# Fewer, larger visits of the 32-row products in a four-layer conditioned kernel: the adapters' generator in pairs, and the attention of a tile in one place

## The chip, the cores and the metric

The kernel runs on one core of a Trainium2 chip. The metric is the device time in microseconds (us) of one execution; a measurement is the median over a few executions. TensorE is called PE in the profile, VectorE DVE, ScalarE ACT, GpSimd POOL, SyncE SP.

## The reference: what is computed

There are 32 sequences of 128 tokens with 512 features, and a vector of 128 condition features for each sequence. Four layers follow each other, all in float32:

```python
# L0: out = (layernorm(x) * weight + bias + tanh(cond @ lin_w.T + lin_b)) * weight + bias
# L1: h = x * (cond @ norm_w.T + 1) * rsqrt(mean(x*x) + eps)
#     val, gate = split(h @ up_w.T);  h = val * gelu(gate)        (2048 wide)
#     y = int8_rounded(h) @ ternary(down_w).T + x
# L2: Wd_b = Wd + 0.1 * (cond @ Wdd.T + bdd)   per sequence, 128 x 512
#     Wu_b = Wu + 0.1 * (cond @ Wdu.T + bdu)   per sequence, 512 x 128
#     x + relu(x @ Wd_b.T + bd) @ Wu_b.T + bu
# L3: x + alpha * attention(gamma * rmsnorm(x) + beta)            (16 heads of 32)
#     x + alpha * swiglu(gamma * rmsnorm(x) + beta)               (2048 wide)
```

The "adapters' generator" is the product `cond @ Wdd.T` and `cond @ Wdu.T` of L2: 32 rows (one for each sequence) by 131,072 columns, with 128 terms each.

## The kernel before

A tile is one sequence: 128 tokens. The kernel has three phases on the same engines, each with one program for each engine in a fixed order: phase A does L0 and L1 and makes all the adapters; phase B does L2 and the attention of L3; phase C does the gated layer at the end. There is no planner; what an engine does next is the order in which `body(t)` of each phase lists it, and semaphores hold an engine back until its inputs are there or a buffer is free. All DMAs but three are issued by SP, whose list is in order too: a wait in it holds back every DMA behind it.

Large products are done in three parts (`product3`, lines 136 to 138): each float32 operand is split into a high and a low part of the type float32r.

**Phase A**, `body(t)` on PE: `up(t, 0)`, a generator, `up(t, 1)`, a generator, `up(t, 2)`, the transposes of the next tile's tokens (`transpose_x`), a third generator in some tiles, `up(t, 3)`, and then `down(p)` of the tile p = t - 1: 16 bf16 products. `up(t, j)` is 24 products, 12 for the gate and 12 for the value. Each of the 64 generators (`generate`, line 686) has four products of float32 with 32 condition columns as weights and 512 columns of the generator's weights streamed; product j writes partitions 32j to 32j + 31 of one bank (`gen_bank`). `gens_of(t)` gives tiles 2 to 27 two or three generators each. The streamed data come by SP (`load_gen`, line 278: two DMAs of 512 KB into `ring`, issued when the generator before has finished with `ring`). ACT empties the bank into `stage` (`gen_out`, line 416), and after each second generator SP writes `stage` to HBM (`flush`, line 287: four DMAs of 128 KB in runs of 128 bytes). `stage` has two buffers, `ring` and `gen_bank` one each.

The tokens of tile t are loaded into `x_t` (two buffers), normalized there by DVE (`layer_norm`), and POOL writes them, scaled by `w2` (line 373), into `x0` (four buffers), which holds the residual until `store` (line 299) writes it out.

**Phase B** is a pipeline over tiles n = t + 1, t, v = t - 1 and w = t - 2. The attention of a tile goes in four chunks c of four heads: `scores(v, c)` on PE, `shift` on DVE (subtracts the maximum, into `shifted`), `exp` on ACT (into `prob`), `sums` on DVE, `normalize` on POOL (line 876), `prob_transpose` on PE (line 1129), `prob_out` on ACT (into `prob_t`, line 928), and `attend` on PE (line 1167): four products of float32, one for each head, with 32 columns of `v_s` as weights and 128 columns streamed, each into its own 32 partitions. `prob` and `prob_t` have two buffers each, by c modulo 2. So `attend(w, 2)` and `attend(w, 3)` stand behind `scores(v, 1)`, and `attend(v, 0)` and `attend(v, 1)` behind the transposes of `x_n` and ahead of `scores(v, 3)`. When all four chunks of w are there, ACT and DVE split the result into `o_hi` and `o_lo`, and `project(3, w)` follows, then DVE's `y_alpha` (line 1116) and POOL's `x3` (line 902). The last seven tiles of phase B are interleaved with the start of phase C.

In the profile a float32 product has two records, one of float32r or bf16 has one; records of one line that follow each other are shown as one row.

Of the kernel before, what the change touches and what calls it, by code (L numbers as in the profile page):

```python
# [23 lines left out]
P = 128  # L24
NT = 32
# [165 lines left out]
def gens_of(t):  # L191

    def first(tile):
        return min(GENS, max(0, tile - FIRST_GEN_TILE) * 5 // 2)

    return list(range(first(t.i), first(t.i + 1)))


def phase_a(nc, sem, g, a, sb, block):
# [13 lines left out]
    ones = Plan(nc, sb.at - D * 4, "a_early")("ones", [P, P])  # L213
# [11 lines left out]
    assert sb.at <= nc.sbuf_usable_end - 16384  # L225
    g.late_at = (nc.sbuf_usable_end - 16384) // 32 * 32
    sb.at = g.late_at
    down_raw = [Plan(nc, sb.at + k * 8192, "a_early")(f"down_raw{k}", [P, Q // C, D]) for k in range(2)]
    ring = sb("ring", [P, 2 * GK, P])
    stage = [sb(f"stage{i}", [P, GI, 2 * FLUSH * GK]) for i in range(2)]  # L230
# [7 lines left out]
    tr_bank, gate_bank, val_bank, gen_bank, y_bank = bank[0], bank[1:3], bank[3:5], bank[6], bank[7]  # L238
# [26 lines left out]
    @block.sync  # L265
    def _(sp):
        def load_x(t):
            sp.dma_start(x_t[t.slot(2)][:, :], a["x"][t.i, :, :]).then_inc(s_x[t.slot(2)], 16)

        def load_down(k, done):  # L270
            sp.dma_start(down_raw[k % 2][:, :, :], a["down_t"][:, k * Q // C:(k + 1) * Q // C, :]).then_inc(done, 16)

        def load_gen(i):
            if i:
                sp.wait_ge(s_gen, i)
            for n in range(2):
                at = i % 8 * 2 * GK + n * GK
                sp.dma_start(ring[:, n * GK:(n + 1) * GK, :], a["gen_t"][i // 8, :, at:at + GK, :])\
                    .then_inc(s_ring[n], 16)

        def flush(n):
            sp.wait_ge(s_gen_out, FLUSH * (n + 1))
            wide = 2 * FLUSH * GK
            per = P // wide
            at = n // per * P + n % per * wide
            for j in range(4):
                sp.dma_start(g.gen_dram[:, j * GI:(j + 1) * GI, at:at + wide],
                             stage[n % 2][j * NT:(j + 1) * NT, :, :]).then_inc(s_gen_stored[n % 2], 16)
# [12 lines left out]
        def body(t):  # L301
            n = t + 2
            if n.exists:
                wait(sp, s["x0"], t, 1, 1)
                load_x(n)
                sp.dma_start(shift[n.slot(2)][:, :], g.row_dram[0, n.i, :].unsqueeze(0).to_broadcast([P, D]))\
                    .then_inc(s_shift[n.slot(2)], 16)
            transpose_h(t - 1)
            store(t - 2)
            if t.i == 0:  # L310
                for k in (2, 3):
                    sp.wait_ge(s_wsum, k - 1)
                    load_down(k, g.parts[k])
            if t.i == 1:
                for k in (0, 1):
                    sp.wait_ge(s_wq, 4 + 3 * (k + 1))
                    load_down(k, s_again[k])
                sp.wait_ge(s_wq, 4 + 3 * 3)
                load_gen(0)
            for i in gens_of(t):  # L320
                if i + 1 < GENS:
                    load_gen(i + 1)
                if i % FLUSH == FLUSH - 1:
                    flush(i // FLUSH)
# [24 lines left out]
    def _(pool):  # L349
# [12 lines left out]
        def body(t):  # L362
# [9 lines left out]
            wait_slot(pool, s_stored, t - LOOP, 1)  # L372
            nc.gpsimd.tensor_tensor(x0[t.slot(LOOP)][:, :], x_t[t.slot(2)][:, :], w2[:, :], ALU.mult)\
# [13 lines left out]
    def _(act):  # L387
# [20 lines left out]
        def gen_out(t, k):  # L408
            for i in gens_of(t)[k:k + 1]:
                n, q = divmod(i, FLUSH)  # L410
                act.wait_ge(s_gen, i + 1)
                if i == 0:
                    act.wait_ge(s_wq, W_QUANTIZED)
                if n >= 2 and q == 0:
                    act.wait_ge(s_gen_stored[n % 2], 16 * 4 * (n // 2))
                nc.scalar.activation(stage[n % 2][:, :, q * 2 * GK:(q + 1) * 2 * GK].rearrange("q i k -> q k i"),
                                     gen_bank[:, :].rearrange("q (k i) -> q k i", k=2 * GK),
                                     ACT.Copy, scale=DELTA).then_inc(s_gen_out, 1)

        def body(t):  # L420
# [3 lines left out]
            gen_out(t, 0)  # L424
# [17 lines left out]
            gen_out(t, 1)  # L442
# [14 lines left out]
            gen_out(t, 2)  # L457
            gelu_block(t, 3)

# [17 lines left out]
    def _(dve):  # L477
# [23 lines left out]
        def mean():  # L501
            dve.wait_ge(s_wtotal, 1)
            nc.vector.tensor_reduce(w_sum[:, C:C + 1], gen_bank[:, 0:C], AX.X, ALU.add).then_inc(s_wq, 1)
# [34 lines left out]
        def token_stats(t):  # L538
            wait_slot(dve, s_x, t, 1)
            nc.vector.bn_stats(stats[t.slot(LOOP)][:, 0:6], x_t[t.slot(2)][:, :]).then_inc(s["stats"], 1)  # L540

        def layer_norm(t):
            st = stats[t.slot(LOOP)]
            wait(dve, s["rstd0"], t, 1, 1)
            nc.vector.tensor_scalar(x_t[t.slot(2)][:, :], x_t[t.slot(2)][:, :], st[:, 6:7], st[:, 9:10],
                                    ALU.subtract, ALU.mult).then_inc(s["xhat"], 1)
# [95 lines left out]
    def _(pe):  # L642
# [36 lines left out]
        def generate(t, k):  # L679
            for i in gens_of(t)[k:k + 1]:  # L680
                for n in range(2):
                    pe.wait_ge(s_ring[n], 16 * (i + 1))
                if i:
                    pe.wait_ge(s_gen_out, i)
                for j in range(4):
                    done = nc.tensor.matmul(  # L686
                        gen_bank[j * NT:(j + 1) * NT, :].rearrange("b (k i) -> b k i", k=2 * GK),
                        cond[:, :], ring[:, :, j * GI:(j + 1) * GI], start=True, stop=True)
# [13 lines left out]
        def body(t):  # L702
            n, p = t + 1, t - 1
            up(t, 0)
            generate(t, 0)
            up(t, 1)
            generate(t, 1)
            if t.i == 1:
                pe.wait_ge(s_wsum, C)
                pe.wait_ge(s_const, 4)  # L710
                nc.tensor.matmul(gen_bank[:, 0:C], ones[:, :], w_sum[:, 0:C], start=True, stop=True)\
# [4 lines left out]
            generate(t, 2)  # L716
            up(t, 3)
            down(p)
# [17 lines left out]
def phase_b(nc, sem, g, a, sb, block, of_a):  # L736
# [175 lines left out]
    def _(act):  # L912
# [5 lines left out]
        def exp(t, c):  # L918
            if t.exists:
                wait(act, s["shifted"], t, C, c + 1)  # L920
                wait(act, s["probt_ps"], t, C, c - 1)
                nc.scalar.activation(prob[c % 2][:, :, :], shifted[c % 2][:, :, :], ACT.Exp).then_inc(s["prob"], 1)
# [102 lines left out]
    def _(dve):  # L1025
# [5 lines left out]
        def shift(t, c):  # L1031
            if t.exists:
# [4 lines left out]
                wait(dve, s["prob"], t, C, c - 1)  # L1037
                nc.vector.tensor_tensor(shifted[c % 2][:, :, :], score,
# [87 lines left out]
    def _(pe):  # L1126
# [30 lines left out]
        def attend(t, c):  # L1157
            if t.exists:
# [6 lines left out]
                for h in range(HC):  # L1165
                    head = slice((c * HC + h) * DH, (c * HC + h + 1) * DH)
                    last = nc.tensor.matmul(b_o[h * DH:(h + 1) * DH, c * P:(c + 1) * P], v_s[t.slot(LOOP)][:, head],  # L1167
                                            prob_t[c % 2][:, h, :], start=True, stop=True)
                last.then_inc(s["o_ps"], 1)

        def body(t, fill=lambda: None, extra=lambda i: None):
# [26 lines left out]
            attend(w, 2)  # L1198
            attend(w, 3)
# [26 lines left out]
            attend(v, 0)  # L1226
            attend(v, 1)
# [18 lines left out]
def phase_c(nc, sem, g, a, out, block, last):  # L1246
# [38 lines left out]
    s2_at = [Plan(nc, at["shifted0"], "c"), Plan(nc, at["x3_0"], "c"), Plan(nc, behind + 4096, "c")]  # L1285
# [681 lines left out]
```

## Time and profile before

| | us |
|---|---|
| median of 3 runs | 2731.06 |
| lowest, highest | 2724.83, 2731.25 |
| the profiled execution, own time | 2725.14 |
| its span, first to last instruction | 2723.3 |
| PE busy | 2616.4 (96%) |
| DVE, ACT, POOL busy | 1388.5 (51%), 1158.1 (43%), 938.2 (34%) |

Phase A ends near 975 us of the span and phase B near 1680 us. Busy time of PE is from the start of a record to its modelled end; records overlap, so the time that a piece of work takes from PE is read from the starts of the rows around it. The mean granted clock of TensorE in the execution was 0.984 of full speed.

### The profile page before, as it was taken

How to read it: one execution, taken by the hardware profiler on the slowest of the kernel's cores; microseconds unless marked ns; L12 is line 12 of the kernel's file. 1: busy time of each engine (PE TensorE's matmuls, PEld its weight loads, DVE VectorE, ACT ScalarE, POOL GpSimd, SP SyncE). 2: the span in 40 equal slices, each digit the busy share in tenths (PEclk: the TensorE clock that was granted, in tenths of full speed). 3: DMA queues.
4: the chain of work that ended last, by engine and by line, in shares of the span. 5: the costliest groups of instructions: out<-in, count | busy, mean ns of one | idle time of the engine just before them, and what ended most of it. 6: DMA issues, size and time to landing. Idle time of an engine off the chain costs nothing.

```text
span 2723.3 us, 36344 instructions
## 1 busy us (share of the span) xinstructions
PE 2616.4 (96%) x12912; PEld 1997.6 (73%) x12912; DVE 1388.5 (51%) x2147; ACT 1158.1 (43%) x2107; POOL 938.2 (34%) x913
## 2 busy tenths in 40 slices
PE   5899999999999989999999997999999999999998
PEld 4676677667667757777777775787788778877886
DVE  4643444434444467777777776445632543263225
ACT  4222222222222156666666774554454445343333
POOL 2121111111111234444444443774334233432333
PEclk7999999999999999999999998999999999999999
DMA  6456666566663241112111213665575547554643
GB/s 256 121 153 167 162 161 164 138 166 162 157 166 91 62 135 59 59 58 77 58 58 62 90 48 126 243 233 182 181 241 201 177 148 256 183 189 146 224 170 120
DMA packets 337025, 398.48 MB, mean 146 GB/s; under 512 B 215216, under 2 KB 219312, under 8 KB 334960
## 3 DMA queue, kind: packets, MB, share of 16 engines
q1 hardware_dynamic: 336480, 395.86, 46.5%
q8 instruction: 87, 1.43, 0.2%
q10 hardware_dynamic: 400, 0.72, 0.1%
q14 instruction: 58, 0.48, 0.1%
HBM read 304.04 MB, written 75.69 MB: 139 GB/s over the span
## 4 chain that ended last, share of the span: by engine, by line
PE 87%; DVE 4%; DMA 2%; ACT 2%; issue 2%; POOL 2%; SPq 1%; ACTq 0%; DVEq 0%; POOLq 0%
PE bank L1863 22%; PE bank L136 17%; PE bank L138 17%; PE bank L137 16%; PE bank L698 4%; PE bank L1129 4%; PE bank L686 2%; PE bank L1167 1%; PE bank L1189 1%; PE bank L1207 1%; DMA c_d_raw<-in_out_t 1%; DVE c_s_lo L1729 1%; DMA a_raw_up_raw<-in_up_t 1%; PE bank L676 1%; PE bank L1841 1%
## 5 line engine op out<-in xcount | busy, mean ns | idle before, releaser
L136 PE MATMUL bank<-a_up_hi,a_h_hi 128*128 128x512 f32 x1024 | 417.0, 407 | 4.9 <-DVE a_up_lo L526 2.6
L138 PE MATMUL bank<-a_up_hi,a_h_lo 128*128 128x512 f32 x1024 | 401.9, 393 | 0.0
L137 PE MATMUL bank<-a_up_lo,a_h_hi 128*128 128x512 f32 x1024 | 401.2, 392 | 0.0
L1863 PE MATMUL bank<-c_u_hi,c_w_hi 128*128 128x512 f32 x896 | 357.8, 399 | 13.2 <-ACT c_u2s L1606 6.1
L1863 PE MATMUL bank<-c_u_lo,c_w_hi 128*128 128x512 f32 x896 | 354.4, 396 | 0.0
L1863 PE MATMUL bank<-c_u_hi,c_w_lo 128*128 128x512 f32 x896 | 353.9, 395 | 0.0
L533 DVE TENSOR_TENSOR a_hidden<-bank,a_hidden 128x512 f32<-128x512 f32 x128 | 88.5, 691 | 478.6 <-PE bank L138 478.6
L136 PEld LDWEIGHTS bank<-a_up_hi,a_h_hi 128*128 128x128 f32 x1024 | 193.9, 189 | 99.5 <-issue 53.7
L405 ACT ACTIVATE a_hidden<-bank 128x512 f32<-128x512 f32 x128 | 76.5, 598 | 435.9 <-PE bank L138 428.2
L138 PEld LDWEIGHTS bank<-a_up_hi,a_h_lo 128*128 128x128 f32 x1024 | 193.6, 189 | 42.5
L1500 POOL TENSOR_TENSOR c_s<-c_s,c_g 128x512 f32<-128x512 f32 x64 | 83.0, 1296 | 407.8 <-ACT c_g L1610 407.8
L137 PEld LDWEIGHTS bank<-a_up_lo,a_h_hi 128*128 128x128 f32 x1024 | 194.1, 190 | 37.9
L876 POOL TENSOR_TENSOR b_prob<-b_prob,b_inv 128x512 f32<-128x512 f32 x128 | 135.1, 1056 | 217.8 <-DVE b_inv L1059 216.6
L1863 PEld LDWEIGHTS bank<-c_u_hi,c_w_hi 128*128 128x128 f32 x896 | 169.2, 189 | 55.5 <-ACT c_u2s L1606 7.8
L368 POOL TENSOR_TENSOR a_stats<-a_stats,keep_small 128x1 f32<-128x1 f32 x32 | 10.5, 329 | 575.3 <-DVE a_stats L580 575.2
L1863 PEld LDWEIGHTS bank<-c_u_hi,c_w_lo 128*128 128x128 f32 x896 | 169.3, 189 | 39.8
L1863 PEld LDWEIGHTS bank<-c_u_lo,c_w_hi 128*128 128x128 f32 x896 | 169.7, 189 | 38.2
L1496 POOL TENSOR_TENSOR c_d_lo<-c_d_raw,c_d_hi 128x512 fp32r<-128x512 f32 x108 | 155.1, 1437 | 113.7 <-ACT c_d_hi L1617 113.7
L136 PE MATMUL bank<-c_d_hi,c_s_hi 128*128 128x512 f32 x432 | 173.4, 401 | 15.1 <-DVE c_s_lo L1729 11.4
L138 PE MATMUL bank<-c_d_hi,c_s_lo 128*128 128x512 f32 x432 | 171.1, 396 | 0.0
L137 PE MATMUL bank<-c_d_lo,c_s_hi 128*128 128x512 f32 x432 | 171.1, 396 | 0.0
L136 PE MATMUL bank<-b_wt_hi,b_ada_hi 128*128 128x512 f32 x384 | 156.7, 408 | 1.5 <-DVE b_ada_lo L1110 1.5
(204 smaller groups left out, 5236.5 us busy)
## 6 DMA issues: line engine op xcount, KB each, us to landing
a_ring<-in_gen_t SPq DMA_DIRECT2D x128, 512.0 KB, 4.6
c_d_raw<-in_out_t SPq DMA_DIRECT2D x128, 256.0 KB, 5.9
c_w_hi<-w_dram SPq DMA_DIRECT2D x48, 512.0 KB, 3.7
c_w_lo<-w_dram SPq DMA_DIRECT2D x48, 512.0 KB, 5.4
c_w_hi<-w_dram SPq DMA_DIRECT2D x48, 384.0 KB, 4.3
c_w_lo<-w_dram SPq DMA_DIRECT2D x48, 384.0 KB, 6.2
gen_dram<-a_stage SPq DMA_DIRECT2D x128, 128.0 KB, 5.0
w_dram<-c_w_hi SPq DMA_DIRECT2D x16, 896.0 KB, 4.6
```

What stands on the lines that cost most here:

```text
L136: nc.tensor.matmul(out, a[0], b[0], start=first, stop=False)
L137: nc.tensor.matmul(out, a[0], b[1], start=False, stop=False)
L138: return nc.tensor.matmul(out, a[1], b[0], start=False, stop=last)
L405: nc.scalar.activation(hidden[:, j * 512:(j + 1) * 512], gate_bank[j % 2][:, :], ACT.Gelu)\
L533: nc.vector.tensor_tensor(part, val_bank[j % 2][:, :], part, ALU.mult).then_inc(s["hid"], 1)
L686: done = nc.tensor.matmul(gen_bank[j * NT:(j + 1) * NT, :].rearrange("b (k i) -> b k i", k=2 * GK), cond[:, :], ring[:, :, j * GI:(j + 1) ...
L698: done = nc.tensor.matmul(y_bank[:, :], hq_t[:, f, :], g.down_q[:, f, :], start=(f == 0), stop=(f == Q - 1))
L876: nc.gpsimd.tensor_tensor(prob[c % 2][:, :, :], prob[c % 2][:, :, :], inv[c % 2][:, :].unsqueeze(2).to_broadcast([P, HC, P]), ALU.mult)\
L1129: last = nc.tensor.transpose(dst[:, c * P:(c + 1) * P], src[:, c * P:(c + 1) * P], g.ident[:, :])
L1496: nc.gpsimd.tensor_tensor(d_lo[n][:, :], d_raw[n][:, :], d_hi[n][:, :].bitcast(F32), ALU.subtract).then_inc(s["d_lo"], 1)
L1500: nc.gpsimd.tensor_tensor(s2[u % Q][:, :], s2[u % Q][:, :], g2[:, :], ALU.mult).then_inc(s["s2"], 1)
L1863: done = nc.tensor.matmul(to[:, :], w[u % 2][:, m, part], x[n][:, c, :], start=first and c + i == 0, stop=c == 1 and i == 2, skip_group_ch ...
```

## The change

- Phase A: `visits_of` replaces `gens_of`: 32 visits of two generators each. A tile has one visit, and six of the tiles 2 to 27 have two. The last visit of a tile stands at the "end", behind `up(t, 3)` and ahead of `down(p)`; the other one, if any, at the "middle", behind `up(t, 1)`. The two generators of a visit write two banks (6 and 5) from two buffers of `ring`; `stage` has one buffer.
- SP loads the two rings of the next visit when the generators of this one are done, then flushes.
- The tokens are loaded into `x0` itself and normalized in place; `x_t` is gone. SP therefore waits, ahead of `load_x(t + 2)`, for the landing of `store(t - 2)`, and does it behind `transpose_h` and `store`.
- Phase B: `shift` writes `prob`, `exp` works in place, `shifted` is gone, and `prob_t` has four buffers. All four chunks of `attend(w, c)` stand behind `scores(v, 1)`.
- Phase C: only the place of a buffer changes its name.

```diff
-def gens_of(t):
+def visits_of(t, place):
...
-        return min(GENS, max(0, tile - FIRST_GEN_TILE) * 5 // 2)
...
+        return min(GENS // 2, max(0, tile - FIRST_GEN_TILE) * 5 // 4)
+    visits = list(range(first(t.i), first(t.i + 1)))
+    return {"middle": visits[:-1], "end": visits[-1:]}[place]
...
-    x_t = [sb(f"x{i}", [P, D]) for i in range(2)]
...
-    ring = sb("ring", [P, 2 * GK, P])
-    stage = [sb(f"stage{i}", [P, GI, 2 * FLUSH * GK]) for i in range(2)]
+    ring = [sb(f"ring{i}", [P, 2 * GK, P]) for i in range(2)]
+    stage = sb("stage", [P, GI, 2 * FLUSH * GK])
...
         def load_x(t):
-            sp.dma_start(x_t[t.slot(2)][:, :], a["x"][t.i, :, :]).then_inc(s_x[t.slot(2)], 16)
+            wait_slot(sp, s_stored, t - LOOP, 1)
+            sp.dma_start(x0[t.slot(LOOP)][:, :], a["x"][t.i, :, :]).then_inc(s_x[t.slot(2)], 16)
...
         def load_gen(i):
-            if i:
-                sp.wait_ge(s_gen, i)
+            if i >= 2:
+                sp.wait_ge(s_gen, i - 1)
...
             transpose_h(t - 1)
             store(t - 2)
+            if n.exists:
+                load_x(n)
...
+            for v in visits_of(t, "middle") + visits_of(t, "end"):
+                for i in (2 * v + 2, 2 * v + 3):
+                    if i < GENS:
+                        load_gen(i)
+                flush(v)
...
+        def gen_out(t, place):
+            for v in visits_of(t, place):
+                if v:
+                    act.wait_ge(s_gen_stored[(v - 1) % 2], 16 * 4 * ((v - 1) // 2 + 1))
+                for q in range(FLUSH):
+                    i = FLUSH * v + q
+                    act.wait_ge(s_gen, i + 1)
...
-            gen_out(t, 0)
...
-            gen_out(t, 1)
+            gen_out(t, "middle")
...
-            gen_out(t, 2)
             gelu_block(t, 3)
+            gen_out(t, "end")
...
+        def generate(t, place):
+            for i in (2 * v + q for v in visits_of(t, place) for q in range(2)):
+                pe.wait_ge(s_ring[i % 2], 32 * (i // 2 + 1))
+                if i >= 2:
+                    pe.wait_ge(s_gen_out, i - 1)
...
             up(t, 0)
-            generate(t, 0)
             up(t, 1)
-            generate(t, 1)
+            generate(t, "middle")
...
-            generate(t, 2)
             up(t, 3)
+            generate(t, "end")
             down(p)
...
-    shifted = [sb(f"shifted{i}", [P, HC, P]) for i in range(2)]
     prob = [sb(f"prob{i}", [P, HC, P]) for i in range(2)]
-    prob_t = [sb(f"prob_t{i}", [P, HC, P]) for i in range(2)]
+    prob_t = [sb(f"prob_t{i}", [P, HC, P]) for i in range(C)]
...
-                wait(act, s["o_ps"], t, C, c - 1)
-                nc.scalar.activation(flat(prob_t[c % 2][:, :, :]), b_probt[:, :], ACT.Copy).then_inc(s["probt"], 1)
+                wait(act, s["o_ps"], t - 1, C, c + 1)
+                nc.scalar.activation(flat(prob_t[c][:, :, :]), b_probt[:, :], ACT.Copy).then_inc(s["probt"], 1)
...
-                wait(dve, s["prob"], t, C, c - 1)
-                nc.vector.tensor_tensor(shifted[c % 2][:, :, :], score,
+                wait(dve, s["probt_ps"], t, C, c - 1)
+                nc.vector.tensor_tensor(prob[c % 2][:, :, :], score,
...
             scores(v, 1)
-            attend(w, 2)
-            attend(w, 3)
+            for c in range(C):
+                attend(w, c)
...
-            attend(v, 0)
-            attend(v, 1)
```

## Rows read from the trace of the kernel before

**Rows 1.** Busy time by engine of the whole execution.
```profile
PE 2616.4 (96%) x12912; PEld 1997.6 (73%) x12912; DVE 1388.5 (51%) x2147; ACT 1158.1 (43%) x2107; POOL 938.2 (34%) x913
```

**Rows 2.** Stretches: length, busy time (records) of each engine, clock, DMA share, GB/s.
```profile
260.00:560.00 300.00, 298.52 (x1410) 209.30 (x1409) 124.01 (x242) 77.47 (x142) 50.62 (x62) 1.00 0.62 161
...
1030.00:1550.00 520.00, 520.00 (x3332) 409.20 (x3329) 380.08 (x649) 337.88 (x650) 242.70 (x227) 1.00 0.19 64
...
1640.00:1700.00 60.00, 40.20 (x177) 28.45 (x178) 37.95 (x45) 23.64 (x32) 19.60 (x18) 0.80 0.37 127
```

**Rows 3.** PE's timeline (start, length): `down`, behind three, two, three and no generators.
```profile
537.12 3.63 PE L698 MATMUL bank<-keep_down_q,a_hq_t 128*128 128x512 bf16 x16
567.80 3.63 PE L698 MATMUL bank<-keep_down_q,a_hq_t 128*128 128x512 bf16 x16
596.00 3.63 PE L698 MATMUL bank<-keep_down_q,a_hq_t 128*128 128x512 bf16 x16
625.37 3.63 PE L698 MATMUL bank<-keep_down_q,a_hq_t 128*128 128x512 bf16 x16
...
880.59 3.63 PE L698 MATMUL bank<-keep_down_q,a_hq_t 128*128 128x512 bf16 x16
906.33 3.63 PE L698 MATMUL bank<-keep_down_q,a_hq_t 128*128 128x512 bf16 x16
```

**Rows 4.** PE's timeline around one generator, and one that waited.
```profile
315.20 0.39 PE L138 MATMUL bank<-a_up_hi,a_h_lo 128*128 128x512 f32 x1
315.51 1.06 PE L686 MATMUL bank<-a_ring,a_cond 128*32 128x512 f32 x8
...
316.85 0.39 PE L137 MATMUL bank<-a_up_lo,a_h_hi 128*128 128x512 f32 x1
...
322.48 1.06 PE L686 MATMUL bank<-a_ring,a_cond 128*32 128x512 f32 x8 [0.23 <-issue]
```

**Rows 5.** The generator's records on PE: nanoseconds, least, median, most.
```profile
L686 PE MATMUL bank<-a_ring,a_cond x512: 589/593/617, 113.2 to 842.8; 128*32 128x512 f32 x171
```

**Rows 6.** PE's timeline: transposes and product, with `attend` between and without; one chunk.
```profile
1217.34 0.66 PE L1129 MATMUL bank<-keep_ident,b_x_n 128*128 128x128 f32 x4
1217.93 0.69 PE L1167 MATMUL bank<-b_prob_t,b_v_s 128*32 128x128 f32 x16
...
1218.88 0.40 PE L137 MATMUL bank<-b_k_lo,b_q_hi 128*128 128x512 f32 x1
...
1222.58 0.60 PE L1129 MATMUL bank<-keep_ident,b_x 128*128 128x128 f32 x4
...
1223.25 0.39 PE L137 MATMUL bank<-b_k_lo,b_q_hi 128*128 128x512 f32 x1
...
1639.54 0.43 PE L1167 MATMUL bank<-b_prob_t,b_v_s 128*32 128x128 f32 x8 [0.33 <-ACT b_prob_t L928]
```

**Rows 7.** Phase B: the chain on DVE and POOL ahead of `prob_transpose(w, 3)`, and PE.
```profile
1222.35 0.69 DVE L1116 TENSOR_TENSOR b_y_alpha<-bank,b_alpha 128x512 f32<-128x512 f32 x1 [0.22 <-PE bank L138]
...
1223.12 1.30 POOL L902 TENSOR_TENSOR b_x<-b_x,b_y_alpha 128x512 f32<-128x512 f32 x1 [3.39 <-DVE b_y_alpha L1116]
1224.37 1.05 POOL L876 TENSOR_TENSOR b_prob<-b_prob,b_inv 128x512 f32<-128x512 f32 x1
...
1226.53 0.60 PE L1129 MATMUL bank<-keep_ident,b_prob 128*128 128x128 f32 x4
```

**Rows 8.** SP's timeline: the loads of `ring` behind the generator of rows 4.
```profile
316.64 0.80 SPq L278 DMA_DIRECT2D a_ring<-in_gen_t  x2
```

**Rows 9.** Line 278, the loads of `ring`: us from issue to landing.
```profile
DMA to landing us min/median/max: 3.5/4.6/6.5
```

**Rows 10.** Line 287, the DMAs of `flush`: us from issue to landing.
```profile
DMA to landing us min/median/max: 2.4/5.0/6.6
```

**Rows 11.** The end of phase B on PE: a wait, and `attend` behind it.
```profile
1669.13 1.11 PE L1129 MATMUL bank<-keep_ident,b_prob 128*128 128x128 f32 x4 [4.47 <-POOL b_prob L876]
1670.17 1.41 PE L1167 MATMUL bank<-b_prob_t,b_v_s 128*32 128x128 f32 x16
```

More of the change, by code:

```diff
@@ L237, in phase_a @@
     assert early.at <= lo_at
-    tr_bank, gate_bank, val_bank, gen_bank, y_bank = bank[0], bank[1:3], bank[3:5], bank[6], bank[7]
+    tr_bank, gate_bank, val_bank, gen_bank, y_bank = bank[0], bank[1:3], bank[3:5], (bank[6], bank[5]), bank[7]
     s_w2, s_w2_ready = sem("a_w2"), sem("a_w2_ready")
@@ L273, in load_gen @@
         def load_gen(i):
-            if i:
-                sp.wait_ge(s_gen, i)
+            if i >= 2:
+                sp.wait_ge(s_gen, i - 1)
             for n in range(2):
                 at = i % 8 * 2 * GK + n * GK
-                sp.dma_start(ring[:, n * GK:(n + 1) * GK, :], a["gen_t"][i // 8, :, at:at + GK, :])\
-                    .then_inc(s_ring[n], 16)
+                sp.dma_start(ring[i % 2][:, n * GK:(n + 1) * GK, :], a["gen_t"][i // 8, :, at:at + GK, :])\
+                    .then_inc(s_ring[i % 2], 16)
         def flush(n):
@@ L287, in flush @@
                 sp.dma_start(g.gen_dram[:, j * GI:(j + 1) * GI, at:at + wide],
-                             stage[n % 2][j * NT:(j + 1) * NT, :, :]).then_inc(s_gen_stored[n % 2], 16)
+                             stage[j * NT:(j + 1) * NT, :, :]).then_inc(s_gen_stored[n % 2], 16)
         def transpose_h(p):
@@ L304, in body @@
                 wait(sp, s["x0"], t, 1, 1)
-                load_x(n)
                 sp.dma_start(shift[n.slot(2)][:, :], g.row_dram[0, n.i, :].unsqueeze(0).to_broadcast([P, D]))\
@@ L319, in body @@
                 load_gen(0)
[L320 to L324, printed above, removed]
+                sp.wait_ge(s_wq, W_QUANTIZED)
+                load_gen(1)
+            for v in visits_of(t, "middle") + visits_of(t, "end"):
[3 more added lines that the diff above has]
+                flush(v)
         sp.dma_start(cond[:, :], a["cond_t"]).then_inc(s_cond, 16)
@@ L406, in gelu_block @@
                     .then_inc(s["gelu"], 1)
[L408 to L418, printed above, removed]
+        def gen_out(t, place):
[5 more added lines that the diff above has]
+                    act.wait_ge(s_gen, i + 1)
+                    if i == 0:
+                        act.wait_ge(s_wq, W_QUANTIZED)
+                    nc.scalar.activation(stage[:, :, q * 2 * GK:(q + 1) * 2 * GK].rearrange("q i k -> q k i"),
+                                         gen_bank[q][:, :].rearrange("q (k i) -> q k i", k=2 * GK),
+                                         ACT.Copy, scale=DELTA).then_inc(s_gen_out, 1)
         def body(t):
@@ L502, in mean @@
             dve.wait_ge(s_wtotal, 1)
-            nc.vector.tensor_reduce(w_sum[:, C:C + 1], gen_bank[:, 0:C], AX.X, ALU.add).then_inc(s_wq, 1)
+            nc.vector.tensor_reduce(w_sum[:, C:C + 1], gen_bank[0][:, 0:C], AX.X, ALU.add).then_inc(s_wq, 1)
             dve.wait_ge(s_wq, 1)
@@ L677, in transpose_x @@
             done.then_inc(s["xn_t"], 1)
[L679 to L684, printed above, removed]
+        def generate(t, place):
[3 more added lines that the diff above has]
+                    pe.wait_ge(s_gen_out, i - 1)
                 for j in range(4):
                     done = nc.tensor.matmul(
-                        gen_bank[j * NT:(j + 1) * NT, :].rearrange("b (k i) -> b k i", k=2 * GK),
-                        cond[:, :], ring[:, :, j * GI:(j + 1) * GI], start=True, stop=True)
+                        gen_bank[i % 2][j * NT:(j + 1) * NT, :].rearrange("b (k i) -> b k i", k=2 * GK),
+                        cond[:, :], ring[i % 2][:, :, j * GI:(j + 1) * GI], start=True, stop=True)
                 done.then_inc(s_gen, 1)
@@ L710, in body @@
                 pe.wait_ge(s_const, 4)
-                nc.tensor.matmul(gen_bank[:, 0:C], ones[:, :], w_sum[:, 0:C], start=True, stop=True)\
+                nc.tensor.matmul(gen_bank[0][:, 0:C], ones[:, :], w_sum[:, 0:C], start=True, stop=True)\
                     .then_inc(s_wtotal, 1)
@@ L920, in exp @@
                 wait(act, s["shifted"], t, C, c + 1)
-                wait(act, s["probt_ps"], t, C, c - 1)
-                nc.scalar.activation(prob[c % 2][:, :, :], shifted[c % 2][:, :, :], ACT.Exp).then_inc(s["prob"], 1)
+                nc.scalar.activation(prob[c % 2][:, :, :], prob[c % 2][:, :, :], ACT.Exp).then_inc(s["prob"], 1)
         def prob_out(t, c):
@@ L1167, in attend @@
                     last = nc.tensor.matmul(b_o[h * DH:(h + 1) * DH, c * P:(c + 1) * P], v_s[t.slot(LOOP)][:, head],
-                                            prob_t[c % 2][:, h, :], start=True, stop=True)
+                                            prob_t[c][:, h, :], start=True, stop=True)
                 last.then_inc(s["o_ps"], 1)
@@ L1284, in phase_c @@
     bias = [put(f"bias{i}", at[f"k_hi{i}"] + 7168, [P, D // 2]) for i in range(2)]
-    s2_at = [Plan(nc, at["shifted0"], "c"), Plan(nc, at["x3_0"], "c"), Plan(nc, behind + 4096, "c")]
+    s2_at = [Plan(nc, at["prob0"], "c"), Plan(nc, at["x3_0"], "c"), Plan(nc, behind + 4096, "c")]
     s2 = [s2_at[0 if j < 9 else 1 if j < 15 else 2](f"s2_{j}", [P, HALF]) for j in range(Q)]
```

16 lines of the change are left out of this document (7 added, 9 removed).

## The prediction

> **What bounds the kernel now.** I read the busy times of the whole execution first: PE is busy for 96% of the span, the next engine for 51% [rows 1]. Next the stretches: in the middle of phase A PE is busy for 298.5 of 300 us, in the middle of phase B for 520 of 520, at full clock, where no other engine passes 73%; only around the end of phase B does PE stand still, and there the granted clock is 0.80 [rows 2]. So time is won where PE has less to do. The number of columns that PE streams is the same after the change, so the question is what its order costs. For that I read PE's timeline by starts, since the records overlap.
>
> From one `down` to the next it is 25.74 us in a tile without generators, 28.20 with two and 29.37 with three [rows 3]. A generator thus takes (28.20 - 25.74) / 2 = 1.23 us from PE, the third one, which stands behind the transposes, 1.17. How much of that is streaming? One record lasts 0.593 us and the eight of a generator 1.06 [rows 4, 5]: the four products write to different columns of the array and run side by side, in two rounds, and the second round adds 1.06 - 0.593 = 0.47, some of it the stagger of the four starts. Two rounds without ends would be 0.86 to 0.94, so 0.29 to 0.37 of each 1.23 is paid for coming and going. At the border it shows directly: up's products start every 0.23 us, but here the last one ahead of the generator starts at 315.20, the generator 0.31 later, and the second one behind it at 316.85, so 1.65 for what would be 0.46 without it [rows 4].
>
> The Trainium skill (TensorEngine Tiling (Array Packing), Key Properties) says that the array is drained when the tiling mode changes, not when only the tile does. The rows agree with its first half: 0.3 us a visit; its second half, taken alone, would make the second generator of a visit cost its rounds only.
>
> Some tiles wait besides. The tile that ends at 567.80 took 30.68 instead of 29.37 [rows 3]. There are two such tiles, two that are 0.37 too long and one 0.09: 3.5 us in all. The place is a generator whose `ring` has just landed: in rows 4 one starts 0.23 late; the load was issued at 316.64, 5.8 us before [rows 8], and landings take up to 6.5 [rows 9].
>
> **Phase A after the change.** 64 visits of one become 32 of two. Before: 14 tiles with two generators and 12 with three, 14 x 2.46 + 12 x 3.63 = 78.0 us, and 3.5 of waits, 81.5. A pair: 1.23 for the first and the two rounds of the second, which I take at 0.87, the low end, since the second generator has its weights, its bank and its data ready: 2.10. From below 2.09, from above 2.17, and 2.29 if each generator pays its full 1.06. For the 26 pairs ahead of `down` I take 2.06: the products behind them are bf16 with a different weight load, no row shows such a border, and I bound its gain by nothing and 0.09. Sum 6 x 2.10 + 26 x 2.06 = 66.2. Gain 15.3, between 12.0 and 17.
>
> What has to keep up. The tightest stretch for `ring` is from a middle visit to the end visit of the same tile, six times. Between two neighbouring generators of one tile lie 6.97 us, 0.31 of them the wait (6.66 where none waits), so `up` is 6.66 - 1.23 = 5.43 [rows 4]; two of them and the transposes (0.67 less a product's 0.23, rows 6) are 11.3. The loads go out when a generator ends, 1.13 us after its start [rows 4, 8], so each has 2.1 + 11.3 - 1.1 = 12.3 us. In it 2 MB must land; one MB takes 4.6 and at most 6.5 [rows 9], so 9.2, at most 13.0. I count no wait. All other visits lie 15 us and more apart, and the 5 waits of before go with them. `stage` has one buffer, so ACT waits in `gen_out` for the flush before, up to 6.6 us [rows 10] behind its issue; PE needs that bank only at the next visit. Both copies of a visit now stand behind the tile's last gelu and ahead of the next tile's first, for which PE waits only at its third `up`: behind `down` and two `up`, over 14 us on [rows 3, 4].
>
> On SP `load_x(t + 2)` now waits for the landing of `store(t - 2)`; behind it wait the ring loads and the flush of this tile. Were both to take the longest landing of these rows, 6.6 [rows 10], that is 13 us in a tile of 28, and DVE wants the tokens only at the start of the next body; if this cover were gone, DVE's chain to the quantized tile would be late by what is missing, and PE behind it. Normalizing in place changes no instruction on DVE or POOL: nothing.
>
> **Phase B after the change.** With a visit of `attend` behind the transposes, the second product behind them starts 1.54 us after them; without, 0.67 [rows 6]. Of the 0.87, 0.06 is a longer record of those transposes, which stays. So 0.81 goes, and the other visit grows by two chunks: one chunk is 0.43 long, two are 0.69 at most (0.65 in the other visit) [rows 6], so 0.22 to 0.26 a chunk. Gain per tile 0.81 - 0.44 = 0.37, from 0.29 to 0.43. That happens in 30 bodies: 11.1. At the end of the phase it turns round: the last tile's chunks 0 and 1, which stood under waits for POOL, now follow its last wait, at the low clock, where 16 records take 1.41 [rows 11], about twice: 0.9 back. Net 10.2, between 7 and 13.
>
> Who loses cover? Ahead of `scores(v, 3)` PE is 0.8 us earlier, so DVE's and POOL's chain to `prob_transpose(w, 3)` has less room: POOL ends `normalize` at 1225.42 and PE comes at 1226.53 [rows 7], 1.1 of room. The chain starts with `project(3, w)` and moves along with PE, but DVE stood idle only 0.22 ahead of `y_alpha` [rows 7] and can come no more than that earlier: room left 1.1 - (0.8 - 0.2) = 0.5. The new waits of `shift` (for the transposes of chunk c - 2) and `prob_out` (for the tile before) are over before their inputs come, because PE does the two in that order. Exp in place costs the same instruction.
>
> **Sum.** 15.3 + 10.2 = 25.5 us. The profiled execution took 2725.1, so 2699.6. The median of the runs shown is 5.9 higher, which gives 2705.6; the runs lie at both ends, and I take the middle, 2702.6.
>
> **The rivals.**
> - *Packs do not join.* Each generator pays its own 1.06, and two chunks their 0.43 each: pairs cost 2.29, gain in A 81.5 - 73 = 8; in B 0.81 - 0.86, nothing. Time 2719 to 2723. Against it: two chunks back to back are 0.65 to 0.69, not 0.86 [rows 6]. The Trainium skill (TensorE: Matmul & The Clock Gate, Part 3) gives a pack's span as one product's length and some 4 ns for each further tile, which, applied to each pack alone, says the same as this rival; rows 6 disagree.
> - *POOL's chain holds phase B.* With room under 0, PE waits for `normalize` and B gives nothing: 2715. For it: 0.5 us is little. Against: the chain is moved with PE.
> - *Rings land a little late* in the six tight stretches, 13.0 against 12.3 and more with the flush: 1 to 2 us each, 6 to 12 in all: 2709 to 2715.
> - *Rings land far too late: slower.* If the two pairs and the flush share the queues so that their landings add, 6.5 + 6.5 + 6.6 = 19.6, the middle-to-end stretch waits 7.3 us six times, and the stretch from an end visit to a middle one (3.5 longer, for `down`) 3.8 six times: 67 - 25 = 42 us slower, 2745. It decides from a landing of 16.2 us. Against it: in phase A the DMA engines move 161 GB/s while busy for 0.62 of the time [rows 2], 260 GB/s when busy, by which the 2.6 MB of two pairs and a flush take 10 us.
>
> **How the numbers follow.** Chances: the forecast 0.72, within 2696 to 2711; packs do not join 0.06; POOL's chain 0.07; late rings 0.08; far too late 0.03; anything else, the half-clock stretches at the end of phase B foremost, 0.04. Range 2694 to 2716, which takes in the bounds of both terms, the place of the median and two of the rivals. A measurement tells 0.3%, 8 us, from no change. Only the first rival's upper part is within that: faster 0.91, same 0.05, slower 0.04.
>
> **What would show it.** Right: 28.2 us from one `down` to the next with one pair becomes 27.8, the tile with two visits 29.9; one row of 16 records of line 686, 1.93 long; no waits at line 686; in phase B a period of 20.55 instead of 20.92 and one row of 32 records of line 1167, about 1.1 long; idle time of PE unchanged or a little up at the end of B. Wrong: waits of line 686 for `ring`, PE waiting for line 876 in the steady part, or pairs 2.2 long. I would be wrong most likely by the size of the borders, then by the six tight stretches.

## The result: 1.1% faster, and where the time went

| | before | changed |
|---|---|---|
| median, us | 2729.36 (4 runs) | 2697.23 (4 runs) |
| lowest, highest | 2724.83, 2731.25 | 2695.88, 2698.85 |
| span of the profiled execution | 2723.3 | 2694.0 |

The ratio is 0.9890, 95% interval 0.9878 to 0.9902, so 27 to 33 us less; in the profiled executions it is 29.3. The forecast was 25.5 less and a time of 2702.6 in a range of 2694 to 2716. Sign, time and range held, and so did the mechanism in the steady tiles. The gain of phase A came out above the bounds set for it (12.0 to 17; it was 17.4), and both ends of phase B came out otherwise than written.

PE is still the bound. First part of the page, and stretches of phases A and B, of the changed kernel (columns as in [rows 1, 2]):

```profile
PE 2589.8 (96%) x12912; PEld 2007.3 (75%) x12912; DVE 1384.3 (51%) x2147; ACT 1151.1 (43%) x2107; POOL 938.8 (35%) x913
```
```profile
260.00:560.00 300.00, 300.00 (x1453) 215.47 (x1453) 130.80 (x259) 78.50 (x144) 51.70 (x62) 1.00 0.65 165
1020.00:1540.00 520.00, 520.00 (x3395) 419.58 (x3394) 383.60 (x661) 343.25 (x668) 248.95 (x233) 1.00 0.19 67
```

The number of products is the same, and 26.6 us of PE's busy time are gone; in the same 300 us of phase A there are 1453 records instead of 1410 [rows 2].

The answer to [rows 3] on PE's timeline: `down` behind one pair, two pairs, one and one.

```profile
301.52 3.63 PE L700 MATMUL bank<-keep_down_q,a_hq_t 128*128 128x512 bf16 x16
331.34 3.63 PE L700 MATMUL bank<-keep_down_q,a_hq_t 128*128 128x512 bf16 x16
359.04 3.63 PE L700 MATMUL bank<-keep_down_q,a_hq_t 128*128 128x512 bf16 x16
386.74 3.63 PE L700 MATMUL bank<-keep_down_q,a_hq_t 128*128 128x512 bf16 x16
```

A tile with one pair takes 27.70 us, one with two 29.82, one without still 25.75. So a pair ahead of `down` costs 1.95 and one at the middle 2.12; before, two generators cost 2.46 [rows 3]. All six tiles with two pairs took 29.82, and no tile waited for `ring`. The borders of both kinds of visit (answering to [rows 4]):

```profile
315.67 0.39 PE L138 MATMUL bank<-a_up_hi,a_h_lo 128*128 128x512 f32 x1
315.99 1.92 PE L688 MATMUL bank<-a_ring,a_cond 128*32 128x512 f32 x16
317.84 0.50 PE L136 MATMUL bank<-a_up_hi,a_h_hi 128*128 128x512 f32 x1
318.19 0.40 PE L137 MATMUL bank<-a_up_lo,a_h_hi 128*128 128x512 f32 x1
...
329.17 0.39 PE L138 MATMUL bank<-a_up_hi,a_h_lo 128*128 128x512 f32 x1
329.48 1.92 PE L688 MATMUL bank<-a_ring,a_cond 128*32 128x512 f32 x16
331.34 3.63 PE L700 MATMUL bank<-keep_down_q,a_hq_t 128*128 128x512 bf16 x16
```

The 16 records are 1.92 long where 8 were 1.06: the second generator adds 0.86, against the 1.23 that one alone took, so it has no border of its own (its two rounds are then 0.43 each). The way in is 0.31 to 0.32 from the last product of `up` in both. Behind the middle pair the second product of `up` comes 0.35 after the first instead of 0.23; behind the end pair `down` shows no such extra, its row is 3.63 long as ever. Nor has `down` a border that the pair could take over: in the tiles without generators it starts 0.23 after the last product of `up`, and the next `up` 3.28 after it, with a pair or without.

In phase B (answering to [rows 6]) the visit of `attend` is one row of 32 records, and nothing stands between the transposes of `x_n` and the scores:

```profile
1191.50 1.08 PE L1166 MATMUL bank<-b_prob_t,b_v_s 128*32 128x128 f32 x32
1212.05 1.08 PE L1166 MATMUL bank<-b_prob_t,b_v_s 128*32 128x128 f32 x32
```
```profile
1201.11 0.66 PE L1128 MATMUL bank<-keep_ident,b_x_n 128*128 128x128 f32 x4
1201.52 0.48 PE L136 MATMUL bank<-b_k_hi,b_q_hi 128*128 128x512 f32 x1
1201.84 0.40 PE L137 MATMUL bank<-b_k_lo,b_q_hi 128*128 128x512 f32 x1
```

The period is 20.53 (mean of 20.52 and 20.55, which alternate) instead of 20.92, from 1217.93 in [rows 6] to the same visit of the next tile:

```profile
1238.85 0.69 PE L1167 MATMUL bank<-b_prob_t,b_v_s 128*32 128x128 f32 x16
```

From transposes to second product it is 0.73 instead of 1.54, 0.81 less; the visit grew from 0.65 to 1.08, 0.43 more; net 0.38.

Where the 29.3 us of the two profiles come from, by the starts of the same instructions:

| stretch | before | changed | less |
|---|---|---|---|
| start to first `down` | 102.88 | 103.86 | -1.0 |
| to the `down` of tile 30 | 854.45 | 837.07 | 17.4 |
| to `attend` of tile 0, chunk 2 before, chunk 0 after | 62.59 | 65.78 | -3.2 |
| to the same of tile 25 | 522.91 | 513.32 | 9.6 |
| to the first product of phase C | 135.48 | 131.03 | 4.4 |
| to the end | 1044.99 | 1042.94 | 2.0 |

The last row is no part of the change: in the profiles of the ten runs below, all with the same phase C, it took 1041.0 to 1045.0. The first row scatters too (101.7 to 104.9). The steady tiles of phase B do not, but its two ends do. Six profiles have the changed phase B as it is (the changed kernel twice, and four of the experiments), two have that of before:

| | before | changed phase B |
|---|---|---|
| start of phase B | 62.6, 63.0 | 64.0 to 66.8 |
| 25 steady tiles | 522.9 | 513.3 |
| the rest up to phase C | 135.5, 134.6 | 128.4 to 132.7 |
| together | 721.0, 720.6 | 705.7 to 711.6 |

So the steady tiles' 9.6 is firm, and the start and the end are each known to two or three us only. All of phase B is worth 9 to 15 us.

### The profile page after: what moved, and what is told of

It is laid out like the page before. It is cut to its first block, busy times and chain, and to the rows that moved or that the text cites. A ratio compares the mean times of both kernels' runs of the same rounds, so it can differ in the third digit from the quotient of the medians.

```text
span 2694.0 us, 36197 instructions
## 1 busy us (share of the span) xinstructions
PE 2589.8 (96%) x12912; PEld 2007.3 (75%) x12912; DVE 1384.3 (51%) x2147; ACT 1151.1 (43%) x2107; POOL 938.8 (35%) x913
## 4 chain that ended last, share of the span: by engine, by line
PE 88%; DVE 4%; DMA 2%; POOL 2%; ACT 1%; issue 1%; SPq 1%; ACTq 0%; DVEq 0%; POOLq 0%
PE bank L1860 22%; PE bank L136 17%; PE bank L138 17%; PE bank L137 17%; PE bank L700 4%; PE bank L1128 4%; PE bank L688 2%; PE bank L1166 1%; PE bank L1188 1%; PE bank L1206 1%; DMA c_d_raw<-in_out_t 1%; DVE c_s_lo L1726 1%; DMA a_raw_up_raw<-in_up_t 1%; PE bank L679 1%; DVE c_u_lo L1708 1%
```

## The experiments

Each ran beside the kernel before on its chip; ratios are against that, with 95% intervals. Periods are read from PE's timeline as above.

**Each phase alone.** The changed phase A with phases B and C of before, and the reverse.

PE's part of the first, against the changed kernel (the rest is cut: `shifted` and the two buffers of `prob_t` come back as well); the second has phase B of the diff above and nothing else of it.

```diff
-            for c in range(C):
-                attend(w, c)
+            attend(w, 2)
+            attend(w, 3)
...
+            attend(v, 0)
+            attend(v, 1)
```

> Phase A of the changed kernel, phases B and C of the kernel before. Borders of PE (each visit of the 32-column products costs about 0.3 us for coming and going): the visits cost 63.4 us instead of 78.0 + 3.5 of waits, so about 18 us in phase A, 16 to 18 of the whole time. Rival, that part of the gain of 29 us in the span comes from how the phases meet (the 3 us that the changed kernel lost at the start of phase B, the 2 us it won at the start of C): then this run and the one with phase B alone do not add up to 29 within 2 us.

> Phase A of the kernel before, phases B and C of the changed one. Borders: 0.37 to 0.38 us a tile in 30 bodies, 11, less up to 1 at the end of the phase: 10 to 11 us less than before. Rival, that the start of phase C also gains by what B changed: 13 to 15 us less, and the gain lies behind the last steady tile.

Phase A alone: ratio 0.9944 (0.9927 to 0.9961), 15 us less. Phase B alone: 0.9947 (0.9930 to 0.9963), 14 us less. Each of these is known to 4 or 5 us. The two make 30, both together 0.9890, also 30: within that the gains are separate. In the profiles the spans fell by 17.2 and 9.3, 26.5 in all against 29.3, within what the start of the kernel and phase C vary. By stretches, phase A alone gave 17.4, as in the changed kernel, and phase B alone 10.1 up to the first product of phase C, which then took 0.4 less. The ratio of phase B alone cannot tell the 10 to 11 expected from the 13 to 15 of the rival; its trace has 10.1, and no gain in phase C. The periods are those of the changed kernel: 27.70 and 29.82 in the one, 20.53 in the other.

**The pairs at the end of a tile taken apart.** Buffers, banks and the order of loads stay as in the changed kernel. The new argument says which generators of the pair are done there (cut).

```diff
+            gen_out(t, "end", (0,))
             gelu_block(t, 3)
-            gen_out(t, "end")
+            gen_out(t, "end", (1,))
...
+            generate(t, "end", (0,))
             up(t, 3)
-            generate(t, "end")
+            generate(t, "end", (1,))
             down(p)
```

> The changed kernel, but the 26 pairs at the end of a tile are taken apart: the first generator ahead of up(t, 3), the second ahead of down; two banks, two rings and one stage stay. Borders: one more visit in each of 26 tiles at about 0.31 us, 8 us slower than the changed kernel; period of a tile 28.0 instead of 27.70. Rival, that the gain of phase A is in the buffers and the earlier loads: no slower than the changed kernel, period 27.7.

PE's timeline, `down` behind one single and one single:

```profile
333.77 3.63 PE L701 MATMUL bank<-keep_down_q,a_hq_t 128*128 128x512 bf16 x16
361.77 3.63 PE L701 MATMUL bank<-keep_down_q,a_hq_t 128*128 128x512 bf16 x16
389.77 3.63 PE L701 MATMUL bank<-keep_down_q,a_hq_t 128*128 128x512 bf16 x16
```

28.00 or 28.01 against 27.70, in every tile of the kind: one visit more costs 0.30 us with the buffers and banks the same (the single that moved has the cheaper way in behind transposes), and PE waited for no load. That is 8 us over 26 visits; the ratio, 0.9925 (0.9908 to 0.9941), is 10 us above that of the changed kernel, with 5 us of uncertainty. In the trace phase A is 7.9 longer. So the borders are the cause; the buffers alone give only the 3.5 us of waits. The single behind the transposes costs 1.17 as before, so the one ahead of `down` costs 28.00 - 25.75 - 1.17 = 1.08, and the second generator of a pair 0.87.

**The end pairs ahead of up(t, 3) instead of ahead of down.**

```diff
-            up(t, 3)
             generate(t, "end")
+            up(t, 3)
             down(p)
...
-            gelu_block(t, 3)
             gen_out(t, "end")
+            gelu_block(t, 3)
```

> The changed kernel, but the 26 end pairs stand ahead of up(t, 3) instead of ahead of down. If the border ahead of the bf16 products is cheaper: period 27.8 to 27.87 instead of 27.70, 3 to 4 us slower. If every border costs the same and only the entry behind transposes is cheaper by 0.06: 1.5 us faster.

```profile
333.64 3.63 PE L700 MATMUL bank<-keep_down_q,a_hq_t 128*128 128x512 bf16 x16
361.43 3.63 PE L700 MATMUL bank<-keep_down_q,a_hq_t 128*128 128x512 bf16 x16
389.24 3.63 PE L700 MATMUL bank<-keep_down_q,a_hq_t 128*128 128x512 bf16 x16
```

27.79 and 27.81, and so on nearly in turn (27.78 to 27.82): 0.10 more than ahead of `down`, though the way in behind transposes is the cheaper one. So the way out into the bf16 products saves more than the way in behind transposes does; the middle visit, which has neither, is 0.17 dearer than the end visit. The ratio is 0.9913 (0.9896 to 0.9929), 6 us above the changed kernel's, of which 2.6 are these tiles; in the tiles with two pairs the end visit now comes 5.4 us sooner, and PE waited three times for `ring`, 1.6 us together. The trace has phase A 6.1 longer too, so the rest of the 6 is real: the six tiles with two pairs took 29.93 to 31.19, 2.5 beyond the 0.10 each (the waits, and pairs that a wait broke in two), and the first tile with a pair 1.2 more, which was not looked into.

**The flush ahead of the loads.** It asks how much room the loads have between a middle visit and the end visit of the same tile.

```diff
             for v in visits_of(t, "middle") + visits_of(t, "end"):
+                flush(v)
                 for i in (2 * v + 2, 2 * v + 3):
                     if i < GENS:
                         load_gen(i)
-                flush(v)
```

> The changed kernel, but SP issues the flush of a visit ahead of the loads of ring, so the loads go out 8 to 10 us later. If the stretch from a middle visit to the end visit is as tight as the trace says (ring lands less than 2 us ahead of its use): PE waits 6 to 9 us at line 688 in six tiles, 35 to 55 us slower, and the granted clock falls behind the waits. If there is more room: under 10 us slower.

PE's waits in phase A of this kernel, and a tile with two pairs followed by one with one:

```profile
PE bank L688 <- DMA a_ring<-in_gen_t: 8.3, 8, 1.5
```
```profile
303.06 3.63 PE L700 MATMUL bank<-keep_down_q,a_hq_t 128*128 128x512 bf16 x16
334.65 3.63 PE L700 MATMUL bank<-keep_down_q,a_hq_t 128*128 128x512 bf16 x16
362.36 3.63 PE L700 MATMUL bank<-keep_down_q,a_hq_t 128*128 128x512 bf16 x16
```

The ratio is 0.9932 (0.9916 to 0.9949), 11 us above the changed kernel's. The six tiles with two pairs took 30.81 to 32.10 instead of 29.82, 1.0 to 2.3 late; the others 27.70. So the mechanism of the rival is real and its place is the one named, but it is three to five times smaller than what I expected here for a tight stretch. The mean granted clock stayed at 0.983. What failed is the delay of the loads. SP's timeline and PE's, around the visits of the second of these tiles:

```profile
321.15 3.10 SPq L288 DMA_DIRECT2D gen_dram<-a_stage  x4
324.30 2.50 SPq L279 DMA_DIRECT2D a_ring<-in_gen_t  x4
```
```profile
331.13 1.07 PE L688 MATMUL bank<-a_ring,a_cond 128*32 128x512 f32 x8
333.65 1.07 PE L688 MATMUL bank<-a_ring,a_cond 128*32 128x512 f32 x8 [1.45 <-DMA a_ring<-in_gen_t]
```

The middle visit starts at 317.53, so the loads go out 6.8 us after it, where the changed kernel has 3.8: 3.0 later and not 8 to 10, because the flush ahead of them takes 3.10 to issue. They landed no sooner than in the changed kernel (median 6.3 against 5.8). The wait breaks the pair in two, which costs a border beside the wait: 8.3 us of waits, 11 in all.

**attend in two visits, both in the later half.** Chunks 0 and 1 behind `scores(v, 1)`, 2 and 3 behind `project(1)`.

```diff
             scores(v, 1)
-            for c in range(C):
+            for c in range(2):
                 attend(w, c)
             if t.exists:
                 wait(pe, s["k"], t - 1, 1, 1)
                 project(1, t, (ada_hi, ada_lo), b_k, s["k_ps"])
+            for c in range(2, C):
+                attend(w, c)
```

> The changed kernel, but chunks 0 and 1 of attend(w) stand behind scores(v, 1) and chunks 2 and 3 behind project(1): two visits again, with the four prob_t buffers and later than before. Borders: 0.3 to 0.4 us a tile over 30 tiles, 9 to 12 us slower, period 20.85 to 20.95 instead of 20.53. Rival, that the gain of phase B comes from moving the chunks away from scores(v, 3) or from the buffers: no slower, period 20.5.

It was more than twice as dear as expected: ratio 0.9996 (0.9986 to 1.0005), 29 us above the changed kernel's, all of phase B's gain and more lost. The period went to 21.36 to 21.51 in most tiles (21.3 to 21.6 in all), and PE waited in 24 tiles of this stretch (1020 to 1540 us):

```profile
PE bank L1128 <- ACT b_x_n L986: 9.3, 24, 0.5
```

My experiment had a second effect in it: ACT's copy of `o` stands in its list ahead of `k_s`, and now waited for the later chunks, with `k_s`, the keys and `x_n` behind it. So it was done again with ACT's copy of `o` moved behind `k_s` and DVE's part of it behind `sums(v, 1)`:

> The split of attend again (chunks 0 and 1 behind scores(v, 1), 2 and 3 behind project(1)), but with ACT's copy of o behind k_s and DVE's behind sums(v, 1), as in the kernel with the late visit, so that nobody queues behind the later chunks. Borders: no waits of PE for x_n in the steady part, period 20.85 to 20.90 against 20.53, 9 to 11 us slower than the changed kernel. If the period stays at 21.4, the 0.9 us of the first split is not the queue on ACT but the price of a second visit.

```profile
1197.09 0.64 PE L1166 MATMUL bank<-b_prob_t,b_v_s 128*32 128x128 f32 x16
1214.34 0.64 PE L1166 MATMUL bank<-b_prob_t,b_v_s 128*32 128x128 f32 x16
1217.91 0.64 PE L1166 MATMUL bank<-b_prob_t,b_v_s 128*32 128x128 f32 x16
1235.16 0.65 PE L1166 MATMUL bank<-b_prob_t,b_v_s 128*32 128x128 f32 x16
```

From one first half (1214.34) to the second half (1217.91) it is 3.57 us, from there to the next first half (1235.16) 17.25, so the period is 20.82 to 20.83, steady over the loop (at most 20.85) and without a wait: 0.30 above the one visit of the changed kernel, and 0.32 above the one visit in the next experiment, which has ACT and DVE in this same order. The ratio is 0.9930 (0.9916 to 0.9943), 11 us above the changed kernel on the same chip. So a second visit is worth 0.30 us here too, and the other 0.5 to 0.7 us of the first split came from where the two copies of `o` stood on ACT and DVE. About 0.4 of it shows as PE's wait for ACT; ACT and DVE were not moved one at a time.

**attend in one visit, ahead of transposes.** All four chunks behind `project(1)`, with ACT and DVE as in the clean split (their edits are cut).

```diff
             scores(v, 1)
-            for c in range(C):
-                attend(w, c)
             if t.exists:
                 wait(pe, s["k"], t - 1, 1, 1)
                 project(1, t, (ada_hi, ada_lo), b_k, s["k_ps"])
+            for c in range(C):
+                attend(w, c)
```

> The changed kernel, but the one visit of attend stands behind project(1) and ahead of the transposes of prob_transpose(v, 0), and ACT and DVE take the split of o behind k_s and sums(v, 1). If the way out into transposes costs less than into float32r products (the weight load behind the visit is 0.142 instead of 0.19 us long): period 20.45, 2 us faster. If all ways out cost the same: no difference. If k_s or o_lo comes late: slower.

The ratio is 0.9886 (0.9870 to 0.9903), the period 20.50 to 20.51. It was run again beside the changed kernel itself:

> The changed kernel itself on this chip, beside the others: 29 to 32 us less than the kernel before, ratio 0.988 to 0.990.

> The kernel with the one visit of attend behind project(1), against the changed kernel on the same chip. Its period was 20.505 against 20.53, so 1 us less over the phase, and the end of phase B was shorter by up to 3 us in one profile: 1 to 3 us faster than the changed kernel. If that was chance: no difference.

The changed kernel took 2697.34 (ratio 0.9889, 0.9874 to 0.9904), this one 2697.29 (0.9890, 0.9875 to 0.9905): no difference. The period was again 20.50, 0.03 less, so the way out into transposes is hardly cheaper than into float32r products, and the 1 us in it was lost again: from the `down` of tile 30 to the first product of phase C it took 710.3 us against 710.0. Where was not looked for. No version here beats the changed kernel.

## Why the prediction was right, and where it was not

**PE bounds, and the borders are the price: right.** Joining two visits was priced at 0.37 a tile in phase B and came to 0.38; taking pairs apart again gave 0.30 in both phases, with all buffers kept. The Trainium skill (TensorEngine Tiling (Array Packing), Key Properties) says that a change of the tiling mode drains the array and a change of the tile does not; the runs agree with both halves: 0.30 us for a visit more, and only 0.86 for a second generator in the same visit. The low end of the prediction's 0.86 to 0.94 for two rounds stood without a row; the 0.86 measured bears it out.

What in the visit makes the border was not tried. These products differ from their neighbours both in width (32 columns of weights) and in type (float32 among float32r or bf16). The transposes speak against the type: they are float32 too, but full-width, and in the changed kernel they come in as

```profile
1205.10 0.60 PE L1128 MATMUL bank<-keep_ident,b_prob 128*128 128x128 f32 x4
1205.54 0.60 PE L1128 MATMUL bank<-keep_ident,b_x 128*128 128x128 f32 x4
1205.89 0.48 PE L136 MATMUL bank<-b_k_hi,b_q_hi 128*128 128x512 f32 x1
1206.21 0.39 PE L137 MATMUL bank<-b_k_lo,b_q_hi 128*128 128x512 f32 x1
```

They start 0.23 after the product ahead of them (1204.87), as any product does. Four transposes take 0.44 with more transposes behind them and 0.67 - 0.23 = 0.44 with float32r products behind them, so going back to float32r costs them nothing. No run has full-width float32 products, or 32-column ones of float32r, in this place, so the width stays the likely cause and not a shown one.

**The pair at 2.10: right for the middle; the end pair was mis-sized.** At the middle it measured 2.12. Ahead of `down` I took 2.06, bounding the gain of that border by 0.09; it measured 1.95, 0.15 below 2.10 and outside that bound. The mis-sized term is that border: 0.17 under the middle pair, of which I counted 0.04, so 26 x 0.11 = 2.9 us. The pairs and the waits with these durations give 78.0 + 3.5 - 26 x 1.95 - 6 x 2.12 = 18.1 instead of 15.3; the stretch of phase A became 17.4 shorter, above the 17 that was its upper bound.

**No wait for `ring`: right in the result, wrong in one step.** I had the loads of a middle visit issued 1.1 us after its start. SP's timeline of the changed kernel ahead of the middle visit that starts at 315.99:

```profile
302.83 8.19 SPq L288 DMA_DIRECT2D gen_dram<-a_stage  x4
311.06 0.56 SPq L306 DMA_DIRECT2D a_shift<-row_dram  x1
311.73 4.98 SPq L295 DMA_TRANSPOSE a_hq_t<-a_h_q  x1
316.75 0.58 SPq L300 DMA_DIRECT2D x_dram<-a_x  x1
319.43 0.34 SPq L269 DMA_DIRECT2D a_x<-in_x  x1
319.81 1.85 SPq L279 DMA_DIRECT2D a_ring<-in_gen_t  x4
```

They went out at 319.81, 3.8 us after the start. The working took SP to be free when the generator ends; it was not. The same DMAs in the kernel before:

```profile
317.79 5.03 SPq L287 DMA_DIRECT2D gen_dram<-a_stage  x4
342.62 1.62 SPq L294 DMA_TRANSPOSE a_hq_t<-a_h_q  x1
```

The four DMAs of the flush took 8.19 us to issue instead of 5.03, and the transposing DMA 4.98 instead of 1.62. It depends on what was issued ahead of them: here that is four loads of `ring`. With the flush ahead of the loads it took 3.10, and the transposing DMA, then right behind the loads, 6.5 to 7.2. After that SP stood for the landing of the store, from 317.33 to 319.43, which the normalization in place makes it do: the prediction names this wait, but did not take it off the tight stretch. The landings of line 279 became longer too, compared with [rows 9]:

```profile
DMA to landing us min/median/max: 3.5/5.8/8.7
```

The four loads went out from 319.81 to 321.24; the last of them took 7.5 and was there at 328.7, 0.8 before the end visit at 329.48. So the cover held, with much less to spare than the 12.3 against 9.2 of the prediction. The expectation of 35 to 55 us for the flush first was wrong: it rightly took the room to be under 2 us, but the loads went out 3.0 later and not 8 to 10.

**POOL's chain: right.** The room was put at 0.5 us. In the changed kernel `normalize` ends at 1208.87 and PE comes to the transposes at 1209.49, 0.6:

```profile
1207.83 1.04 POOL L876 TENSOR_TENSOR b_prob<-b_prob,b_inv 128x512 f32<-128x512 f32 x1
```

**The ends of phase B: wrong in both places.** I gave the start nothing, and the end the 0.37 of five bodies less 0.9, so 1.0. At the start 3.2 us were lost. Phase B alone lost 2.2 of it, phase A alone 0.4. PE's waits in this stretch of the changed kernel, those that differ:

```profile
PE bank L1188 <- ACT b_x_t L943: 2.7, 2, 1.9
PE bank L1128 <- POOL b_prob L876: 1.1, 1, 1.1
PE bank L136 <- DVE b_ada_lo L1109: 0.8, 1, 0.8
```

PE waits 1.1 us for `normalize` where it waited 0.3, since the two chunks that stood ahead of it are gone; this is so in all six profiles with the changed phase B. It waits 2.7 for ACT's `x_t` where it waited 0.8, and 0.8 for `ada_lo` where it waited 1.5. The wait for `x_t` comes and goes: in the two profiles with the changed phase B where it is 0.8, the start lost 1.4 and 1.9, in the four where it is 2.6 to 2.8 it lost 2.2 to 4.2. It is 2.5 with phase A alone too, though, where only 0.4 was lost. The granted clock had a mean of 0.95 in this stretch in the profiles of before and of phase A alone, and of 0.89 to 0.92 with the changed phase B. How much of the loss is the clock's, and why it is lower, was not tried. In the other direction the last tiles gave 4.4. In three tiles that are interleaved with phase C the period fell from 21.98 to 21.40 and in a fourth from 21.11 to 20.53, by 0.58 each and not 0.37. Before, PE came to the transposes of `x_n` late there:

```profile
1551.57 0.60 PE L1129 MATMUL bank<-keep_ident,b_prob 128*128 128x128 f32 x4
1552.31 0.66 PE L1129 MATMUL bank<-keep_ident,b_x_n 128*128 128x128 f32 x4
```

0.74 us lie between the two, where the steady tiles of before have 0.43; in the changed kernel the second follows 0.45 after the first in this place. What held PE there was not looked for, and of the 0.31 only 0.20 remains in the period. What is left of the 4.4, 2.1, lies in the tail, where PE waits for others and the granted clock falls (0.69 and 0.72 in the last 18 us of the two); it was not taken apart further. In the other profiles the end gave 2.8 to 7.1.

**The rivals.** "Packs do not join" fell at once (0.86 and 0.43 added, not 1.06 and 0.86). POOL's chain and the late rings did not come, the second by a small margin. The slower one needed landings of 16 us; the longest was 8.7.

**The size.** 25.5 forecast, 29.3 in the span; the median is 5.4 below the forecast, 3.7 of it by the gain and the rest by where the profiled execution lies among the others. More than forecast: 2.1 in phase A, 0.4 in the steady tiles of phase B, 3.4 at its end, 2.0 in phase C. Less: 3.2 at the start of phase B, 1.0 at the start of the kernel. The last terms of both are scatter. That the sum came so near is in part luck: 3.4 more at one end of phase B and 3.2 less at the other cancel, and neither was foreseen.

## What to carry to other kernels

Where PE is the bound, count how often its list changes between full-width products and products of 32 columns: here each such visit cost 0.3 us beyond its streaming, whether it was short (0.65 us) or long (1.9), so put them together, and put them ahead of the products with the cheapest way out. Before moving work to a later place, list what stands behind its consumer on the consumer's own engine; that, not the move itself, made the first split of `attend` more than twice as dear. Room computed from issue times of the old kernel shrinks when issues are bunched: here DMAs issued behind others also took longer to issue, and every wait on that queue comes on top.

## What the runs showed of the hardware that was not expected

- The way out of a visit of 32-column products is 0.17 us cheaper into bf16 products (pair 1.95) than into float32r ones (2.12).
- The time for which a DMA holds SP's queue depends on what is ahead of it: the four DMAs of a flush 5.03 us before, 8.19 behind four loads and 3.10 ahead of them; one transposing DMA 1.62 before, 4.98 here and 7.23 right behind four loads.
